# Two-layer graph network on one core: one-hots from the first step of a chunk, row statistics moved from its end to its start, count stores in one piece

## The diff under test

Three things are changed. The 12 one-hot pairs of the next chunk are made after steps 0, 3, 6, 9, 13, 16, 19, 22, 26, 29, 32 and 36 (they were made after 3, 5, 8, 11, 14, 17, 20, 23, 26, 29, 32 and 35), and `levels` follows after steps 12, 25 and 39 (it was 14, 26 and 38). The row statistics are taken after steps 4, 6 and 8, with their aggregation after 5, 7 and 9 (they were at 37, 39, 41 and 38, 40, 42). SyncE stores the counts of all three blocks behind the loads of x (it stored two of them ahead of the loads).

```diff
-OH_AT = [3 + 32 * i // (CB * BB - 1) for i in range(CB * BB)]
+OH_AT = [36 * i // (CB * BB - 1) for i in range(CB * BB)]
 BUILT_AT = [OH_AT[BB * i + BB - 1] + 3 for i in range(CB)]
 FINISH_AT = 2
 PRESENT_AT = 42
-MEASURE_AT = (37, 39, 41)
 AHEAD = 3
...
                         for b in chunk(c - 1):
                             store_x1(b)
-                    if c + 1 < NCH:
-                        for b in chunk(c + 1)[0:2]:
-                            store_counts(b)
                     for b in chunk(c):
                         load_x(b)
                     if c + 1 < NCH:
-                        for b in chunk(c + 1)[2:]:
+                        for b in chunk(c + 1):
                             store_counts(b)
...
                         weights(c, u)
                         if u == FINISH_AT and c:
                             finish(c - 1)
-                        if c and u in MEASURE_AT:
-                            measure(chunk(c - 1)[MEASURE_AT.index(u)])
-                        if c and u - 1 in MEASURE_AT:
-                            gather_up(chunk(c - 1)[MEASURE_AT.index(u - 1)])
+                        if c and u in (FINISH_AT + 2, FINISH_AT + 4, FINISH_AT + 6):
+                            measure(CB * (c - 1) + (u - FINISH_AT) // 2 - 1)
+                        if c and u in (FINISH_AT + 3, FINISH_AT + 5, FINISH_AT + 7):
+                            gather_up(CB * (c - 1) + (u - FINISH_AT) // 2 - 1)
                         if more:
                             for i in range(BB * len(chunk(c + 1))):
                                 if OH_AT[i] == u:
```

## What the kernel has to compute

```python
def _L0_gnn_ref(x, Wv, bv, wq, bq, wk, bk, src, dst):
    h = x @ Wv + bv
    q = h @ wq + bq
    k = h @ wk + bk
    e = q[src] + k[dst]
    c = jnp.where(e > 0, e, NEG_SLOPE * e)
    m = jax.ops.segment_max(c, dst, num_segments=n)
    ex = jnp.exp(c - m[dst])
    s = jax.ops.segment_sum(ex, dst, num_segments=n)
    attn = ex / s[dst]
    msg = h[src] * attn[:, None]
    out = jax.ops.segment_sum(msg, dst, num_segments=n)
    return out
...
h = jnp.maximum(_layernorm(x, axis=-1), 0.0)
x = x + _L0_gnn_ref(h, ...)
h = jnp.maximum(_layernorm(x, axis=-1), 0.0)      # needs mean and variance of the new x
x = x + _L1_gnn_ref(h, ...)
```

## Where the time went without the edit

| | before |
|---|---|
| time, median of 3 | 2168.67 us (2167.66 to 2170.27) |
| profiled execution, its own time | 2168.67 us |
| its span | 2166.9 us |
| TensorE busy | 2066.0 us (95%) |
| VectorE busy | 1578.0 us (73%) |
| ScalarE busy | 1593.2 us (74%) |
| granted TensorE clock, 200 to 1400 us | 1.00 |
| TensorE busy, 600 to 1000 us | 395.44 of 400 us |
| VectorE busy, 600 to 1000 us | 387.57 of 400 us |
| ScalarE busy, 600 to 1000 us | 347.50 of 400 us |

### Profiler output for the unedited kernel

One profiled execution on the slowest core, in us unless ns is written; L12 is line 12 of the kernel. 1 busy time (PEld: TensorE's weight loads), 2 busy tenths in 40 slices (PEclk: granted clock), 3 DMA queues, 4 the chain that ended last, 5 costly groups with the idle time before them and its releaser, 6 DMA issues.

```text
span 2166.9 us, 37089 instructions
## 1 busy us (share of the span) xinstructions
PE 2066.0 (95%) x14122; PEld 1737.3 (80%) x14122; DVE 1578.0 (73%) x3188; ACT 1593.2 (74%) x3864; POOL 106.0 (5%) x98
## 2 busy tenths in 40 slices
PE   5779999999999999999999999995999999999997
PEld 4658888888888888888888888874888888888886
DVE  7689999999999999999999999987222222222222
ACT  3569889889889889889889889886555555555553
POOL 5120100010000100100000000002000000000000
PEclk9869999999999999999999999998999999999999
DMA  6022111121111211211121111106444444343330
GB/s 181 12 100 83 63 75 66 70 85 65 70 75 65 80 75 64 81 75 63 73 77 63 73 75 63 73 16 213 177 143 144 144 145 143 140 140 139 139 139 18
DMA packets 64562, 204.96 MB, mean 95 GB/s; under 512 B 11389, under 2 KB 50635, under 8 KB 51835
## 3 DMA queue, kind: packets, MB, share of 16 engines
q1 hardware_dynamic: 59899, 195.88, 24.5%
q0 software_dynamic: 2800, 5.33, 0.9%
q10 hardware_dynamic: 1680, 1.31, 0.3%
HBM read 110.99 MB, written 91.51 MB: 93 GB/s over the span
## 4 chain that ended last, share of the span: by engine, by line
PE 85%; DVE 9%; issue 3%; DMA 2%; ACT 1%; POOL 0%; POOLq 0%; DVEq 0%; SPq 0%
PE ps_a L1911 24%; PE ps_q L1821 11%; PE ps_m L1821 11%; PE ps_k L1821 11%; PE ps_a L1821 11%; PE ps_o L1868 4%; PE ps_t L1813 3%; PE ps_o L1813 3%; PE ps_h L1841 3%; DVE tl L1431 2%; DVE tl L1437 1%; DVE ohk L1419 1%; DVE ohl L1416 1%; PE ps_t L1860 1%; DVE v_stats L1308 1%
## 5 line engine op out<-in xcount | busy, mean ns | idle before, releaser
L1911 PE MATMUL ps_a<-halves,tur 128*128 128x512 f32 x2303 | 555.2, 396 | 0.9 <-DVE usum L1479 0.9
L1638 ACT ACTIVATE tl<-tl,q 128x384 f32<-128x384 f32 (+1 forms) x833 | 502.3, 603 | 61.2 <-DVE tl L1431 59.7
L1431 DVE SCALAR_TENSOR_TENSOR tl<-K,q,K 128x384 f32<-128x384 f32 (+1 forms) x833 | 497.9, 598 | 45.5 <-ACT K L1655 21.8
L1911 PEld LDWEIGHTS ps_a<-halves,tur 128*128 128x128 f32 x2303 | 428.9, 188 | 90.0 <-DVE usum L1479 1.4
L1437 DVE SCALAR_TENSOR_TENSOR tl<-tl,Cr 128x384 f32<-128x384 f32 (+1 forms) x833 | 447.2, 537 | 1.1 <-ACT tl L1638 0.6
L1647 ACT ACTIVATE djunk<-Cr 128x384 bf16<-128x384 bf16 (+1 forms) x833 | 426.8, 512 | 0.1
L1821 PE MATMUL ps_q<-hv,tl 128*128 128x257 f32 x1274 | 385.9, 390 | 8.0 <-DVE tl L1437 7.7
L1821 PE MATMUL ps_m<-hv,tl 128*128 128x257 f32 x1176 | 358.2, 387 | 3.7 <-DVE tl L1437 3.7
L1821 PE MATMUL ps_a<-hv,tl 128*128 128x257 f32 x1176 | 358.1, 387 | 3.6 <-DVE tl L1437 3.6
L1821 PE MATMUL ps_k<-hv,tl 128*128 128x257 f32 x1176 | 357.5, 387 | 3.6 <-DVE tl L1437 3.6
L1479 DVE TENSOR_TENSOR usum<-ps_a,ulo 128x256 f32<-128x256 f32 x49 | 20.8, 425 | 445.5 <-ACT ulo L1708 445.5
(11 more groups left out here) (178 smaller groups left out, 1677.9 us busy)
## 6 DMA issues: line engine op xcount, KB each, us to landing
countd<-Cr SPq DMA_DIRECT2D x49, 1568.0 KB, 5.8
ctb<-countd SPq DMA_DIRECT2D x49, 1568.0 KB, 6.6
x1d<-dx SPq DMA_DIRECT2D x49, 128.0 KB, 1.8
ux<-x1d SPq DMA_DIRECT2D x49, 128.0 KB, 6.3
dx<-in_x SPq DMA_DIRECT2D x48, 128.0 KB, 2.1
out<-uy SPq DMA_DIRECT2D x48, 128.0 KB, 6.5
f_in<-x1d SPq DMA_DIRECT2D x9, 640.0 KB, 9.4
xa<-in_x SPq DMA_DIRECT2D x2, 1536.0 KB, 18.7
```

Of the source, the lines that this page charges most:

```text
L1431: V.scalar_tensor_tensor(out=tl[:, t % NT, 0:n * W], in0=K1[c % 2][:, 0:n * W], scalar=q8[:, u:u + 1], in1=K2[c % 2][:, 0:n * W], op0=ALU. ...
L1638: A.activation(tl[:, t % NT, 0:n], tl[:, t % NT, 0:n], ACT.Exp, bias=q2[:, u:u + 1]) \
L1911: last = TE.matmul(ps_a[b % 2][:, 0:2 * D], tur[j][:, v, :], halves[:, u, :], start=(u == 0), stop=(u == NK - 1))
```

## A guess before measuring

TensorE was taken to set the pace in layer 0, with VectorE close behind. 1.6 us more at each of 15 changes of chunk, 24 us, less 2 to 3 us for wider spacing, gave 2190 us, range 2176 to 2201.

## Timing with the edit

Run time went up by 0.98%.

The changed kernel takes 2190.30 us, median of 4 (2187.95 to 2192.71), against 2169.47 us (2167.66 to 2171.20) for the kernel before: ratio 1.0098, 95% interval 1.0086 to 1.0109. It is slower, by 1%. The profiled execution has a span of 2190.8 us, against 2166.9.

What follows compares the result with a forecast made beforehand.

Steps and rivals of the forecast that it cites:

- The core of the sum: At each of 15 changes of chunk in layer 0, TensorE stalls 3.2 us against 1.6, so 24 us more.
- waits before steps 7 and 10: Behind the second one-hot pair and the three statistics, TensorE waits about 1.2 us before step 7 and 0.9 before step 10.
- the slipped finish: The one-hot pair after step 0 delays the finish from 638.1 to about 639.5; TensorE stalls about 1.0 us there.
- The total of the steps: TensorE's stalls at one change of chunk, counted through the steps: 3.2 us against 1.6.
- the discount for wider spacing: Wider spacing of the one-hot pairs takes 2 to 3 us off the total.
- stores and loads have room: Stores and loads were said to have room after the change; no time was put on them.
- the time freed in steps 37 to 42 buys nothing: Late in a chunk, VectorE waits anyway, so moving the statistics away from there gains nothing.

## Afterwards

### Why the prediction was right, and where its account was not

**The main cause.** The kernel is slower because the three row statistics of each chunk (0.42 us each on VectorE, with aggregations about 1.6 us) were moved from late steps, behind which VectorE waits anyway (2.07 us for the keys at the change of chunk looked at), to the steps just behind a finish, where TensorE has no weights in hand. With that move alone the kernel took 2186.68 us against 2168.26, ratio 1.0087. Between two finishes of full chunks it then takes 83.15 us against 81.53, and just as long with everything changed: 1.6 us more, which is the length of the work. With the statistics in the middle of the chunk and all else changed, it was 81.72 us, and the kernel took 2169.81.

**The size of this term was right.** 2190 us was forecast, within 2176 to 2201, and 2190.30 was measured. The core of the sum was 1.6 us more at each of 15 changes of chunk, 24 us. The 14 intervals with equal ends grew by 1.61 us each. The reading behind it was that TensorE leads the pace but uses up its three steps of weights at each change of chunk. That holds: going through the steps by hand had put waits before steps 7 and 10, of 1.2 and 0.9 us, and the trace after has them there, with 0.83 and 0.72 us in the brackets and 1.0 and 0.9 us from start to start.

**The stall that had no net price: the slipped finish.** The prediction let TensorE stall about 1.0 us a chunk on the first finished row, since a pair of one-hots now precedes the finish. The finish slips by 1.23 us (10.01 against 8.78 us behind the key wait), and TensorE loses 1.1 us there, in two waits: 0.30 us in the brackets for the weights of step 2, which the pair delays too, and 0.23 us for the finished row. But this isn't a price. The two waits of the kernel before, which cost 1.2 us together, are gone in return, and with the one-hots moved alone the 14 intervals took 1141.58 us against 1141.48. Work that is done early in a row of equal work is missing later; a stall at its head is to be set against those that it saves. The total of the steps was right as it counted all of them to step 10, 3.2 us against 1.6 (from start to start 3.0 against 1.2 at one change of chunk); read as a list of causes it blames the wrong part.

**The step that failed: the discount for wider spacing, and the first chunk.** The wider spacing of the one-hots was to take 2 to 3 us off. It took nothing off: with the one-hots alone the kernel took 2171.64 us against 2168.26, and the full chunks were as long as before. The prediction had no term for the first chunk. It has no lead when it starts; the pair after its step 0 delays the second weights, and TensorE waits 2.06 us for them, where it waited 0.27. With that chunk's pairs alone put back, the kernel took 2186.95 us and the stage up to the first finish 2.5 us less. (The clock granted to TensorE from 150 to 160 us, a mix of its levels of 1.2 and 2.4 GHz, was 0.67 against 0.87 before; but with 0.82 there, in the run with the statistics in the middle, the stage was nearly as long, 86.7 us against 87.0, where it took 82.6 before.)

**The other step that failed: the last chunk.** The prediction held that stores and loads have room, and that the time freed in steps 37 to 42 buys nothing. This holds for the order of the stores (2167.80 against 2168.26 us when only it was changed) but not for the last chunk. There SyncE's load of x waits for a statistic, and the loads of layer 1 stand behind it in the same queue. The early statistics let them go 17.6 us earlier, which gives back 9.4 us on the way into layer 1. The same early loads let GpSimd's cast run inside the last chunk, where it makes four of VectorE's weight instructions take 1.54 to 1.66 us, for 4.8 us more. With the last chunk's statistics late both vanish together (27.61 us for the last chunk and 50.4 us from its finish to the steady part of layer 1, against 27.61 and 50.2 before); with the cast alone held back, the slow instructions are gone and the last chunk takes 28.21 us in place of 32.45. The Trainium skill, "SBUF — State Buffer", section "Who interferes with whom", says that a VectorE instruction with two inputs in SBUF contends with a GpSimd instruction that reads SBUF; the trace agrees, as the slow instructions have two such inputs, the cast reads SBUF, and the slowness lasts from 1483.45 to 1489.43 us while the cast runs from 1483.17 for 6.19 us.

**So the closeness of 2190.0 to 2190.3 is partly luck.** The statistics cost 24 us over the chunks, where the forecast had 24 less a discount of 2 to 3 us that isn't there. The terms left out are some 3 us in the first chunk (4.4 less the 1.4 us by which its finish slips, which come back later), 4.8 us in the last chunk, and 9.4 us the other way: together 1.6 us less, which is close to what the discount took off. The mechanism of the full chunks, by far the largest term, is what the forecast had.

**What stays open.** Between two finishes, the losses at one change of chunk grew by 1.7 us from start to start and the intervals by 1.6 us; where the rest is made up wasn't looked for. The 0.5 us of the first chunk that neither its one-hots nor the slipped finish explain, and 0.6 us of the last chunk, stay open. The start of layer 0 lies between 145.3 and 149.6 us in nine profiled executions, and no part of the change explains it; the difference of single spans is uncertain by as much. Between the two places of the statistics (steps 4 to 9 and 20 to 25) none was tried, so that the first harmless step isn't known.

### What to carry to other kernels

When two engines run nearly equal, it isn't the amount of work that matters but where it stands against the lead of the producer. Find the step at which the consumer last waits for it, and put side work behind that; here 1.6 us of work cost 1.6 us a chunk in the steps just behind a finish, and 0.2 us in the middle. Then follow each moved event to the queues that wait for it, above all at the last turn of the loop, where the next stage stands in line behind them.

### What the runs showed of the hardware

A GpSimd cast of about 1.5 us stretches a VectorE instruction of 0.28 to 0.34 us with two SBUF inputs to 1.54 to 1.66 us, one for each cast, so that four casts cost the last chunk 4 to 5 us. With the casts held back until the last weights were used, the longest such instruction was 0.375 us and the chunk 4.2 us shorter. It needs no data in common: the one writes layer 1's count tiles, the other layer 0's weights.
